# Attention's beginning: ten unread products on TensorE, second unit's first scores behind its maxima, its shift rows sent by two queues

## What was changed

Ten matrix products of `ident` (128x128) and `mask_row` (128x512), plain f32, are put on TensorE; they write the bank of `pv`, and nothing reads them before `pv` overwrites it. Eight stand ahead of the first `stat` product, one ahead of the first turn of the shift rows, one between the scores of steps 0 and 1. VectorE's clearing of the `pv` bank and the wait for it are removed. The scores of the first pair of heads of step 4 move behind two of the three fills and behind `pv` of step 2. The second unit's four shift rows DMAs are issued two by SyncE and two by ScalarE, where SyncE issued all four.

```diff
--- before.py
+++ after.py
@@ -982,7 +982,7 @@
     nc = k.nc
     STEPS, FIRST, LAST, STREAM, FILL, SLOT, SHIFTS, OUTS = attention_plan()
     NU, NS = len(UNITS), len(STEPS)
-    RBANKS, PSLOTS = 3, 6
+    RBANKS, PSLOTS, UNREAD = 3, 6, 8
     counts = []
     with ExitStack() as ctx:
         uq, uk = ([first_rows[n], k.sb(f"group_{what}", [P, PAIRS, T], F32, ctx)] for n, what in enumerate("qk"))
@@ -1010,7 +1010,7 @@
         inverted = k.counter("denominators_inverted")
         slot_full, slot_read, pv_done = k.counter("score_slot_full"), k.counter("score_slot_read"), k.counter("pv_done")
         out_copied, cut, divided = k.counter("pv_copied_out"), k.counter("probs_masked"), k.counter("out_rows_divided")
-        v_cleared, v_ready, acc_cleared = k.counter("v_cleared"), k.counter("v_ready"), k.counter("acc_cleared")
+        v_cleared, v_ready = k.counter("v_cleared"), k.counter("v_ready")
         NL = NROWS * 16
         OWN = [n for n, (u, s, c, h) in enumerate(STREAM) if c == UNITS[u][1]]
         DIAG = [t for t, (u, kt) in enumerate(STEPS) if kt >= QC * UNITS[u][1]]
@@ -1049,7 +1049,7 @@
 
                 def load_shift(u):
                     sp.wait_ge(slot_read.sem, read_to("shift", u))
-                    load_shift_rows(sp, u, range(HG // 2 if u == 0 else HG))
+                    load_shift_rows(sp, u, range(HG // 2 if u < 2 else HG))
 
                 sp.wait_ge(stored[1].sem, stored[1].at(0))
                 load_k(sp, uk[0], parts_dram[1], 0, slice(BANK, 2 * BANK), begun[1])
@@ -1159,6 +1159,9 @@
                             copy_out(LAST.index(n - 2))
                     elif kind == "shift":
                         take_shift(n, m)
+                        if n == 1:
+                            act.wait_ge(slot_read.sem, read_to("shift", 1))
+                            load_shift_rows(act, 1, range(HG // 2, HG))
                     else:
                         take_out(n, m)
 
@@ -1174,6 +1177,10 @@
                         pe.wait_ge(stat_used.sem, stat_used.at(n + 1 - RBANKS))
                     nc.tensor.matmul(ring[n % RBANKS][:, 0:width], rounded(uq[b][rows, h // 2, at:at + P]), rounded(uk[b][rows, h // 2, c * BANK:c * BANK + width]),
                                      start=True, stop=True, tile_position=(rows.start, 0)).then_inc(stat_full.sem, 1)
+
+                def keep_busy():
+
+                    nc.tensor.matmul(acc[:], w["ident"][:], w["mask_row"][:], start=True, stop=True)
 
                 def fill(t, third):
                     for n in FILL.get((t, third), []):
@@ -1238,20 +1245,27 @@
                                                 start=kt == 0, stop=kt == QC * j + QC - 1, tile_position=(0, 32 * h))
                     last.then_inc(pv_done.sem, 1)
 
+                for _ in range(UNREAD):
+                    keep_busy()
                 fill(-1, 0)
+                keep_busy()
                 turn_shift(0)
                 fill(-1, 1)
                 for hp in range(2):
                     scores(0, hp)
                 pe.wait_ge(v_ready.sem, v_ready.at(1))
-                pe.wait_ge(acc_cleared.sem, acc_cleared.at(1))
                 for t in range(NS + 1):
-                    if t + 1 < NS:
+                    late = t + 1 == FIRST[1]
+                    if t == 0:
+                        keep_busy()
+                    if t + 1 < NS and not late:
                         scores(t + 1, 0)
                     fill(t, 0)
                     if t > 0:
                         pv(t - 1)
                     fill(t, 1)
+                    if late:
+                        scores(t + 1, 0)
                     if t + 1 < NS:
                         scores(t + 1, 1)
                     fill(t, 2)
@@ -1274,7 +1288,6 @@
                     o = yt[:, u % 2, :].rearrange("p (t h x) -> p t h x", h=HG, x=32)
                     nc.vector.reciprocal(rden[:, u % 2], o[:, :, :, D]).then_inc(inverted.sem, 1)
 
-                nc.vector.memset(acc[:], 0.0).then_inc(acc_cleared.sem, 1)
                 ahead_of = {u: min([n for (at, _), items in FILL.items() for n in items if at >= t + 3] + [len(STREAM)]) for t, units in OUTS.items() for u in units}
                 for n, (u, s, c, h) in enumerate(STREAM):
                     for done in range(NU):
@@ -1320,7 +1333,7 @@
         out_copied.done(NU)
         divided.done(NU)
         cut.done(2 * len(DIAG))
-        for sig in (v_cleared, v_ready, acc_cleared):
+        for sig in (v_cleared, v_ready):
             sig.done(1)
         if first_norm:
             k.counter("first_norm").done(NQ)
```

## What the kernel has to compute

```python
scores = einsum('bqhd,bkhd->bhqk', q, k) / sqrt(D)      # D = 8, T = 2048, 16 heads
causal = tril(ones((T, T), dtype=bool))
scores = where(causal, scores, -1e30)
p = softmax(scores, axis=-1)
y = einsum('bhqk,bkhd->bqhd', p, v)
```

## Baseline

| | before |
|---|---|
| median of 3 runs | 2383.02 us |
| profiled execution, its own time | 2386.77 us |
| span of the profile | 2385.0 us |
| mean granted TensorE clock | 0.877 |
| TensorE matmul busy | 1936.0 us (81%) |
| VectorE busy | 1677.1 us (70%) |
| ScalarE busy | 1374.0 us (58%) |
| VectorE maxima from `stat` (L1294), busy | 724.7 us, 1152 instructions |
| ScalarE exponents (L1124), busy | 822.8 us, 960 instructions |

### One profiled run, no edit

How to read it: one execution, slowest core, us unless ns; L and a number is a source line. 1 busy time by engine, 2 the same in 40 slices (tenths; PEclk the granted TensorE clock), 3 DMA queues, 4 the chain that set the end, 5 groups by cost and what they waited for, 6 DMA issues and landing times. The chain is left out here.

```text
span 2385.0 us, 38939 instructions
## 1 busy us (share of the span) xinstructions
PE 1936.0 (81%) x12970; PEld 1046.3 (44%) x12970; DVE 1677.1 (70%) x4201; ACT 1374.0 (58%) x2027; POOL 455.2 (19%) x816
## 2 busy tenths in 40 slices
PE   5899899975699974687899899957557999999839
PEld 3433333333477753464333333337334333333338
DVE  6688798747466777567798898632696897888423
ACT  4257667865378865435367677832543466677712
POOL 4010120110245430220101110133000010211233
PEclk8599999996899986897699999978865799999959
DMA  7342020001201000006032020014024402200034
GB/s 218 81 72 37 3 38 2 2 33 32 79 38 40 38 18 1 1 1 174 17 59 38 3 38 2 2 47 176 25 59 118 72 13 26 38 2 2 2 106 159
DMA packets 47527, 113.89 MB, mean 48 GB/s; under 512 B 11952, under 2 KB 21426, under 8 KB 43144
## 3 DMA queue, kind: packets, MB, share of 16 engines
q1 hardware_dynamic: 40308, 96.84, 17.2%
q0 software_dynamic: 5088, 11.24, 1.5%
q10 hardware_dynamic: 1964, 3.70, 0.4%
HBM read 62.39 MB, written 32.64 MB: 40 GB/s over the span
## 5 line engine op out<-in xcount | busy, mean ns | idle before, releaser
L1124 ACT ACTIVATE probs<-score 128x1024 f32<-128x1024 f32 x960 | 822.8, 897 | 429.1 <-PE score L1223 423.1
L1294 DVE TENSOR_REDUCE max_part<-stat 128x1 f32<-128x512 f32 x1152 | 724.7, 682 | 94.0 <-PE stat L1175 86.2
L1237 PE MATMUL pv<-probs,v_ones 128*9 128x512 f32 (+3 forms) x3840 | 458.4, 551 | 0.6 <-ACT out_turned L1117 0.6
L1291 DVE CUSTOM_DVE_ANT_0 masked_scores<-stat,mask_row 128x128 f32<-128x128 f32 (+3 forms) x768 | 346.8, 487 | 145.3 <-PE stat L1175 142.2
L1175 PE MATMUL stat<-first_group_k,first_group_q 64*128 64x512 f32 (+2 forms) x960 | 364.2, 496 | 41.5 <-PEq L708 16.1
L1175 PE MATMUL stat<-group_k,group_q 64*128 64x512 f32 (+2 forms) x960 | 337.4, 407 | 16.2 <-DVE max_part L1294 7.7
L1175 PEld LDWEIGHTS stat<-first_group_k,first_group_q 64*128 64x128 f32 x960 | 176.7, 215 | 288.3 <-DVE max_part L1294 174.6
L1175 PEld LDWEIGHTS stat<-group_k,group_q 64*128 64x128 f32 x960 | 157.8, 185 | 279.2 <-DVE max_part L1294 162.1
L1223 PE MATMUL score<-first_group_q,first_group_k 64*128 64x512 f32 x960 | 251.3, 423 | 32.0 <-ACT probs L1124 19.6
L1223 PE MATMUL score<-group_q,group_k 64*128 64x512 f32 x960 | 229.8, 418 | 40.4 <-ACT probs L1124 31.3
L1920 ACT ACTIVATE abs_act_ps<-abs_act_ps 128x1024 f32<-128x1024 f32 (+3 forms) x176 | 167.5, 952 | 46.8 <-PE abs_act_ps L1873 43.2
(11 more groups left out here) (369 smaller groups left out, 2488.7 us busy)
## 6 DMA issues: line engine op xcount, KB each, us to landing
tile_wv<-expert_wv SPq DMA_DIRECT2D x38, 512.0 KB, 3.2
q_parts<-early_parts_t SPq DMA_DIRECT2D x21, 512.0 KB, 3.8
k_parts<-early_parts_t SPq DMA_DIRECT2D x12, 512.0 KB, 4.7
group_k<-k_parts SPq DMA_DIRECT2D x24, 256.0 KB, 11.9
group_q<-q_parts SPq DMA_DIRECT2D x24, 256.0 KB, 18.2
head_q<-q_parts SPq DMA_DIRECT2D x32, 128.0 KB
head_k<-k_parts SPq DMA_DIRECT2D x32, 128.0 KB
first_group_q<-pad_rows SPq DMA_DIRECT2D x6, 512.0 KB, 5.6
```

The costliest lines, as they stand in the source:

```text
L1124: nc.scalar.activation(probs[:, n % PSLOTS, :, 0:width], sc[m % 2][:, :, 0:width], ACT.Exp, scale=scale).then_inc(slot_read.sem, 1)
L1237: last = nc.tensor.matmul(acc[32 * h:32 * h + D + 1, f:BANK], v9[:, kt, g * HG + h, :], probs[:, (2 * t + h // 2) % PSLOTS, h % 2, 0:BANK ...
L1291: nc.vector.tensor_tensor_reduce(masked[:, at % 2, 0:width], ring[n % RBANKS][:, 0:width], w["mask_row"][:, BANK - width:BANK], 1.0, NEG, ...
L1294: nc.vector.reduce_max(into, ring[n % RBANKS][:], AX.X).then_inc(stat_used.sem, 1)
```

## A guess before measuring

PE at 1.2 GHz was taken to bound most of each attention's first 60 us. Per attention 9.5 - 8 - 4 - 3, some 5.5 us gained, 16 to 17 in three: 2366 us, range 2340 to 2402.

## Measured

The kernel now needs 0.86% more time.

The kernel became slower: 2403.14 us, the median of 5 runs (2397.89 to 2411.07), against 2383.02 us before. The ratio of after to before is 1.0086, 95% interval 1.0055 to 1.0116. The profiled execution of after took 2398.89 us, with a span of 2397.1 us and a mean granted clock of 0.887, a little above the 0.877 of before. So the clock did go up, and the time went up too.

What follows compares the result with a forecast made beforehand.

Steps and rivals of the forecast that it cites:

- The cost of the eight: Ahead of each attention's first stat product: eight unread products on the path cost 7.6 to 15 us, about 9.5 expected.
- with the clock up from the start the next 50 us would fall towards VectorE's own work: Each attention, 80 to 130 us in the first: higher clock shrinks five windows towards VectorE's work, gaining some 8 us.
- The first unit's own stretch: Attention's start, up to 80 us: narrower waits give perhaps 3 us per attention.
- the other two products stand where TensorE waits anyway: Two unread products beyond the eight: placed where PE waits anyway, so the sum gives them no cost.
- The shift rows: Second unit's first scores: of their 4.13 us wait for shift rows, 4 us is covered per attention.
- The way to the other side that the forecast named: First maxima at VectorE's pace, grant back to 0.50: each attention pays 11 us, regains 4; near 2404 us; slower's chance 0.27.

## Looking back

### Why the prediction was wrong

The forecast was 2366 us, 17 us faster, and the kernel became 20 us slower. The main cause of the loss is the eight unread products ahead of the first `stat` product: without these eight, and with all else of the change kept, the kernel took 2383.23 us, ratio 1.0005; with them 2403.14 us, ratio 1.0086.

- **The cost of the eight was sized rightly.** The forecast put them on the path at 9.5 us in each attention. They took 9.58, 8.61 and 8.51 us in the profiled execution, some 27 us in all. The medians with and without them differ by 20 us. The two kernels were timed in different rounds, and the intervals of their ratios (1.0055 to 1.0116 and 0.9987 to 1.0022) are wide enough to hold either figure. The traces show no gain that would make up the difference.
- **The step that failed: that with the clock up from the start the next 50 us would fall towards VectorE's own work, worth 8 us in each attention.** The clock was up, 1.00 from 75 to 80 us, but 5.7 us after the first `stat` product it was at 0.50 again, and it stayed there through a stretch of 35 us (90 to 125) in which TensorE's records fill 33.64. With sixteen products it fell just the same. So this term was worth nothing: from the first `stat` product to the end of the last `pv` product the three attentions took 446.3, 449.0 and 451.2 us with the eight and 446.1, 446.6 and 447.3 without, and the mean grant of the first 90 us of each was no higher with them (0.73, 0.68, 0.68) than without (0.73, 0.70, 0.70). What a high clock would be worth there, had it held, no run shows.

  The term was also counted in part twice: its five windows take in that of 100 to 110 us, in which TensorE was busy for 5.87 us only because it held the wait of 4.13 us for the shift rows, which the sum priced by itself.

  The Trainium skill, page "TensorE: Matmul & The Clock Gate", section "Part 1: The HAM clock gate (the "warmup" mystery)", says that the default state is throttled and that activity releases the throttle. The trace agrees with that at the eight dense 128x128 products, under which the grant rose from 0.50 to 1.00. The busy share that the profile gives does not tell the grant, though: after the change the records fill 33.64 us of 35 at 0.50 (90 to 125 us) and 46.06 us of 50 at 1.00 (150 to 200 us), mostly of the same kinds of products. Such a record is also not a measure of the columns streamed: at 1.00 a `stat` product of 128 columns took 310 ns and one of 512 columns 506 ns, four times the columns in 1.6 times the record.
- **The first unit's own stretch was worth 0.5 us, not 3.** VectorE sets the pace there, 7.67 us of work in 8. The group of thirteen `stat` products behind the first three took 5.21 us at 1.00, while it took 5.85 us at 0.50. The first turn of the shift rows (the row maxima turned on TensorE) came 9.20 us after the first `stat` product with the eight and 9.70 without.
- **That the other two products stand where TensorE waits anyway was wrong.** The waits there are shorter than the products. These are the lines of the kernel before at the two places:

```profile
75.65 0.39 PE L1203 MATMUL score<-ident,row_max_parts 128*32 128x128 f32 x1 [0.60 <-POOL row_max_parts L1092]
82.56 0.69 PE L1223 MATMUL score<-first_group_q,first_group_k 64*128 64x384 f32 x2 [0.78 <-ACT probs L1124]
```

  TensorE waited 0.60 and 0.78 us, and each product took 2.07 us at 1.2 GHz. The one ahead of the turn began at 82.38 us and the turn at 84.25, while its rows of maxima had been ready since 83.00 (the second of GpSimd's two instructions began at 82.78 and took 0.22). Against the kernel with the later scores and the two queues alone, the kernel with the two products had its first turn 1.2 us later and its first score of step 1 2.4 us later. Most of that is made good by the third unit's turn (67.0 us after the first `stat` product against 66.8), yet the medians of the two kernels differ by 8.6 us (2383.23 and 2374.67). Where the rest goes stays open.
- **The shift rows went as forecast, only smaller.** The wait of 4.13 us fell to 0.25. Alone, the later scores and the two queues made the kernel 2374.67 us, ratio 0.9971: 7 us off by the ratio and 9 by the medians, in three attentions, where 12 were counted. The time from the turn to the scores that need its rows fell only from 4.52 to 3.70 us; the rest of the gain is work done in the meantime.
- **The way to the other side that the forecast named came closest:** the grant back at 0.50 soon after the products, VectorE setting the pace of the first maxima, near 2404 us. The rows already showed the risk: TensorE was busy 8.79 us of 10 from 80 to 90 us, at 0.50. That its time fits 2403.14 us so well is in part luck. It has TensorE sparsely used at full clock, and the records fill 4.62 us of the 5 from 75 to 80 us; and it has each attention pay 11 us and get back 4, where the eight took 8.5 to 9.6 us and the order of the scores and the queues gave about 3 in each of the first two.

### What to carry to other kernels

Work that only raises the clock must stand where the engine is idle for a reason that the work does not prolong: here it stood just behind the border of two stages, while in two of the three attentions 7 us of idle time ahead of that border stayed idle. Whether the products would pay if they stood ahead of the border was not tried. Before paying for a higher clock, look at who is the pacer right behind it and whether the work that follows has ever held the high clock in the trace. Here another engine was the pacer, and the clock bought 0.5 us. And measure the parts of a bundled change apart: one part of this one was a gain of 0.3%, hidden under a loss of 1.4%.

### What the runs showed of the hardware

- The granted clock stayed at 0.50 in a stretch of 35 us (90 to 125 us of the whole change) in which TensorE's records fill 33.64 us. Nearly all of them are of products that load 64 rows or 9 columns of the array. That alone does not explain it: from 150 to 200 us, mostly with the same kinds of products, the grant was 1.00 at 46.06 us of 50. What makes the difference stays open.
- The grant rose to 1.00 under products that load all 128x128. In the first attention this was some 5 us after the first of them had begun, as the mean grant of 0.72 from 65 to 75 us gives.
- A fast clock did not last longer for having been held longer: after 8 and after 16 dense products it fell 5.7 and 5.8 us after the first `stat` product in the first attention. In the second attention of the whole change it was 1.00 from 1127 to 1132 us and 0.51 from 1132 to 1137.
- An execution's time scatters more than the difference of two good kernels: the kernel without the eight took 2368.23 to 2389.47 us in its runs. In the profiled execution of before, the third attention took 457.3 us against 449.1 and 449.2 of the other two; its mean grant over the 90 us behind its first `stat` product was 0.61, theirs 0.67.
